# Causal masks of attention: from mask products on TensorE to two VectorE operations, and a rolled loop written out

**Profiler page.** The page is one execution under the profiler, slowest core; times in us unless marked ns, Lnnn a source line. Parts: engine busy times, 40 slices in busy tenths (PEclk is TensorE's granted clock), DMA queues, the critical chain, the costliest instruction groups (busy, mean ns, idle before and its releaser), DMA issues. The chain is left out here.

```text
span 1046.0 us, 13900 instructions
## 1 busy us (share of the span) xinstructions
PE 845.7 (81%) x4837; PEld 470.4 (45%) x4837; DVE 658.1 (63%) x1044; ACT 411.3 (39%) x597; POOL 250.4 (24%) x287
## 2 busy tenths in 40 slices
PE   2545447689999999999899999998857897788764
PEld 0222226456465464564554655644324444444331
DVE  4999981451753726717427447174126999999994
ACT  1343331004435234243253342443525655555552
POOL 4968744001020020020100200200012333333311
PEclk9999999659999998999899999998968999999996
DMA  6334443306013060050050310750031111110000
GB/s 183 92 98 150 142 162 86 66 2 151 11 46 88 11 157 18 3 131 11 24 140 11 93 49 4 217 197 12 11 126 46 51 51 41 61 41 12 20 21 30
DMA packets 43828, 74.84 MB, mean 72 GB/s; under 512 B 9453, under 2 KB 20871, under 8 KB 43639
## 3 DMA queue, kind: packets, MB, share of 16 engines
q1 hardware_dynamic: 38375, 59.85, 19.4%
q0 software_dynamic: 5392, 14.16, 5.3%
HBM read 31.63 MB, written 16.92 MB: 46 GB/s over the span
## 5 line engine op out<-in xcount | busy, mean ns | idle before, releaser
L992 DVE TENSOR_REDUCE attn_part_max<-attn_work 128x1 f32<-128x512 f32 (+3 forms) x384 | 199.8, 551 | 138.7 <-PE attn_work L866 106.5
L955 ACT ACTIVATE attn_probs<-attn_scoresT 128x1024 f32<-128x1024 f32 (+1 forms) x192 | 152.1, 811 | 200.3 <-PE attn_scoresT L915 136.5
L863 PE MATMUL attn_work<-attn_k_stack,attn_q_stack 96*128 96x512 f32 (+3 forms) x384 | 152.2, 444 | 14.4 <-DVE attn_part_max L992 5.5
L838 PE MATMUL attn_work<-xT,attn_w 128*128 128x512 f32 x576 | 147.6, 410 | 5.2 <-issue 3.3
L1375 PE MATMUL feed_gu<-xT,feed_xT 128*128 128x352 bf16 x512 | 94.4, 345 | 43.9 <-DVE feed_gu_sb L1272 43.9
L817 POOL TENSOR_TENSOR attn_attnT<-attn_out_copy,attn_rdenom 128x512 f32<-128x512 f32 x16 | 20.5, 1278 | 456.4 <-DVE attn_rdenom L1024 456.4
L912 PE MATMUL attn_scoresT<-attn_q_stack,attn_k_stack 98*128 98x512 f32 (+3 forms) x384 | 124.7, 401 | 3.1 <-DMA attn_q_stack<-attn_max_rows 2.8
L838 PEld LDWEIGHTS attn_work<-xT,attn_w 128*128 128x128 f32 x576 | 110.6, 197 | 35.8 <-issue 10.2
L863 PEld LDWEIGHTS attn_work<-attn_k_stack,attn_q_stack 96*128 96x128 f32 x384 | 76.6, 206 | 105.6 <-DVE attn_part_max L992 90.7
L1375 PEld LDWEIGHTS feed_gu<-xT,feed_xT 128*128 128x128 bf16 x512 | 52.3, 106 | 82.8 <-DVE feed_gu_sb L1272 51.6
L886 PE MATMUL attn_outT<-attn_probs,attn_v 128*32 128x512 f32 (+3 forms) x768 | 83.5, 507 | 2.6 <-ACT attn_out_copy L966 2.6
(11 more groups left out here) (114 smaller groups left out, 1122.7 us busy)
## 6 DMA issues: line engine op xcount, KB each, us to landing
attn_q_stack<-attn_qk SPq DMA_DIRECT2D x96, 128.0 KB, 3.6
attn_k_stack<-attn_qk POOLq DMA_DIRECT2D x64, 128.0 KB, 4.6
h_scratch<-prep_hid SPq DMA_DIRECT2D x16, 256.0 KB, 2.0
attn_k_stack<-attn_qk SPq DMA_DIRECT2D x32, 128.0 KB, 4.4
attnT_scratch<-attn_attnT SPq DMA_DIRECT2D x16, 256.0 KB, 2.4
feed_attn_in<-attnT_scratch SPq DMA_DIRECT2D x16, 256.0 KB, 3.0
feed_h_in<-h_scratch SPq DMA_DIRECT2D x16, 256.0 KB, 2.7
out_dram<-feed_y SPq DMA_DIRECT2D x16, 256.0 KB, 2.0
```

The source lines that it names most:

```text
L838: mm = pe.matmul(bank[:, :], w[:, y, wp, kc, :], xT[:, xp, kc, b * S + c * C:b * S + (c + 1) * C], start=(m == 0 and kc == 0), stop=(m == ...
L863: mm = pe.matmul(bank[:, 0:nk], q_stack[b][0:3 * HD, h, t * P:(t + 1) * P], k_stack[b][0:3 * HD, h, k0:k0 + nk], start=True, stop=not diag ...
L955: act.activation(probs[:, s % 2, hp * 2:hp * 2 + 2, 0:nq], scoresT[hp][:, :, 0:nq], ACT.Exp, scale=SM_SCALE).then_inc(probs_made, 1)
L992: dve.tensor_reduce(part_max[:, k0 // C, h, t:t + 1], work[u][:, 0:nk], AX_X, ALU.max, negate=True).then_inc(work_free[u], 1)
```

**Timings so far.**

| | before |
|---|---|
| median of 3 runs | 1046.83 us (1046.08 to 1048.26) |
| profiled execution, its own time | 1047.85 us |
| span of its trace | 1046.0 us |
| TensorE matmul busy | 845.7 us (81%) |
| VectorE busy | 658.1 us (63%) |
| ScalarE busy | 411.3 us (39%) |
| mean granted TensorE clock | 0.938 |
| mask products L866 | 256, busy 62.9 us, 246 ns each |
| mask products L915 | 256, busy 58.2 us, 233 ns each |

**Task.**

```python
def attn(x, W_qkv, W_out):                 # x is layernorm(h), (2, 1024, 512)
    qkv = einsum('btc,fc->btf', x, W_qkv)
    q, k, v = split(qkv, 3, axis=-1)       # then 16 heads of 32
    att = einsum('bhqd,bhkd->bhqk', q, k) / sqrt(32)
    att = where(tril(ones((T, T))), att, -inf)
    att = softmax(att, axis=-1)
    out = einsum('bhqk,bhkd->bhqd', att, v)
    return einsum('btc,oc->bto', out.reshape(B, T, C), W_out)
```

**Modification.** The masks become float32 tiles: `mask_keys` is 128 x 512 with the triangle in its last 128 columns, `mask_queries` is 128 x 128. In the maxima pass, the 32 of each piece's 48 score products that reach the diagonal are reduced by one `tensor_tensor_reduce` of VectorE (add the mask, negate, take the minimum over the row) that also writes its result over the bank; the other 16 keep `tensor_reduce`. In the attended steps whose block lies on the diagonal (8 of 12), VectorE adds the mask in place to 128 x 2 x 128 of PSUM for each pair of heads, and ScalarE waits for that in place of TensorE. All 512 mask products go. The hardware loop over the middle groups becomes a Python loop, so its instructions are written out once for each group.

```diff
--- before.py
+++ after.py
@@ -585,8 +585,8 @@
     rdenom = sb("rdenom", [P, C])
     attnT = sb("attnT", [P, 2, C])
     go = sb("go", [P, 1])
-    mask_keys = sb("mask_keys", [P, P], BF16)
-    mask_queries = sb("mask_queries", [P, P], BF16)
+    mask_keys = sb("mask_keys", [P, C])
+    mask_queries = sb("mask_queries", [P, P])
 
     scoresT = [ps(f"scoresT{u}", [P, 2, C]) for u in range(2)]
     outT = ps("outT", [P, C])
@@ -606,6 +606,7 @@
     neg_max_made = sem("neg_max_made")
     max_rows_in = [sem(f"max_rows_in{u}") for u in range(2)]
     scoresT_made = sem("scoresT_made")
+    scoresT_masked = sem("scoresT_masked")
     probs_made = sem("probs_made")
     probs_used = sem("probs_used")
     out_copied = sem("out_copied")
@@ -623,6 +624,8 @@
     STEPS = [(c, j, max(c * C, j * P), (c + 1) * C - max(c * C, j * P))
              for c in range(NC) for j in range((c + 1) * C // P)]
     NS = len(STEPS)
+    DIAGONAL = [j * P >= c * C for c, j, _, _ in STEPS]
+    ND = sum(DIAGONAL)
 
 
     SCORES = [(h, t, k0, min(C, (t + 1) * P - k0)) for h in range(GH) for t in range(QT)
@@ -698,7 +701,7 @@
         half(None, (0, 0, 0))
         half((0, 0, 0), (1, 1, 0), weights=True)
         half((1, 1, 0), (2, 0, 1))
-        with eng.Fori(1, G - 1) as g:
+        for g in range(1, G - 1):
             half((g * 2, 0, g), (g * 2 + 1, 1, g), weights=True)
             half((g * 2 + 1, 1, g), (g * 2 + 2, 0, g + 1))
         half((2 * G - 2, 0, G - 1), (2 * G - 1, 1, G - 1))
@@ -787,7 +790,8 @@
             pool.memset(out, value).then_inc(masks_made, 1)
             pool.wait_ge(masks_made, n + 1)
 
-        pool.affine_select(out=mask_keys[:, :], in_=mask_keys[:, :], compare_op=ALU.is_ge,
+        last = mask_keys[:, C - P:C]
+        pool.affine_select(out=last, in_=last, compare_op=ALU.is_ge,
                            fill=MASKED, base=0, pattern=[[-1, P]], channel_multiplier=1
                            ).then_inc(masks_made, 1)
         pool.wait_ge(masks_made, 6)
@@ -859,12 +863,8 @@
                         pe.wait_ge(masks_made, 7)
                     for k in range(3):
                         pe.wait_ge(stack_in[b][k], stacked(i, b, k))
-                diagonal = k0 + nk == (t + 1) * P
                 mm = pe.matmul(bank[:, 0:nk], q_stack[b][0:3 * HD, h, t * P:(t + 1) * P],
-                               k_stack[b][0:3 * HD, h, k0:k0 + nk], start=True, stop=not diagonal)
-                if diagonal:
-                    mm = pe.matmul(bank[:, nk - P:nk], identb[:, :], mask_keys[:, :],
-                                   start=False, stop=True)
+                               k_stack[b][0:3 * HD, h, k0:k0 + nk], start=True, stop=True)
             else:
                 pe.wait_ge(neg_max_made, i * 3 + 3)
                 mm = pe.transpose(bank[0:GH * QT, 0:P], neg_max_parts[:, c, :, :].rearrange("p h t -> p (h t)"),
@@ -908,12 +908,8 @@
                 pe.wait_ge(probs_made, i * 2 * NS + max(2 * s + hp - 1, 0))
             for h2 in range(2):
                 h = hp * 2 + h2
-                diagonal = j * P >= c * C
                 mm = pe.matmul(scoresT[hp][:, h2, 0:nq], k_stack[b][0:3 * HD + 2, h, j * P:(j + 1) * P],
-                               q_stack[b][0:3 * HD + 2, h, q0:q0 + nq], start=True, stop=not diagonal)
-                if diagonal:
-                    mm = pe.matmul(scoresT[hp][:, h2, 0:P], identb[:, :], mask_queries[:, :],
-                                   start=False, stop=True)
+                               q_stack[b][0:3 * HD + 2, h, q0:q0 + nq], start=True, stop=True)
             mm.then_inc(scoresT_made, 1)
 
         turns(pe, prepare, attend_slot)
@@ -949,7 +945,10 @@
             if s < NS and slot < 2:
                 c, j, q0, nq = STEPS[s]
                 hp = slot
-                act.wait_ge(scoresT_made, i * 2 * NS + 2 * s + hp + 1)
+                if DIAGONAL[s]:
+                    act.wait_ge(scoresT_masked, i * 2 * ND + 2 * sum(DIAGONAL[:s]) + hp + 1)
+                else:
+                    act.wait_ge(scoresT_made, i * 2 * NS + 2 * s + hp + 1)
                 if later(i, 1) or s >= 2:
                     act.wait_ge(probs_used, i * NS + max(s - 1, 0))
                 act.activation(probs[:, s % 2, hp * 2:hp * 2 + 2, 0:nq], scoresT[hp][:, :, 0:nq],
@@ -989,8 +988,14 @@
                     if later(i, 1):
                         dve.wait_ge(neg_max_made, i * 3)
                 dve.wait_ge(work_made, pieces(i, b, n) + 1)
-                dve.tensor_reduce(part_max[:, k0 // C, h, t:t + 1], work[u][:, 0:nk], AX_X, ALU.max,
-                                  negate=True).then_inc(work_free[u], 1)
+                if k0 + nk == (t + 1) * P:
+                    dve.tensor_tensor_reduce(
+                        out=work[u][:, 0:nk], in0=work[u][:, 0:nk], in1=mask_keys[:, C - nk:C], scale=-1.0,
+                        scalar=3.0e38, op0=ALU.add, op1=ALU.min,
+                        accum_out=part_max[:, k0 // C, h, t:t + 1]).then_inc(work_free[u], 1)
+                else:
+                    dve.tensor_reduce(part_max[:, k0 // C, h, t:t + 1], work[u][:, 0:nk], AX_X, ALU.max,
+                                      negate=True).then_inc(work_free[u], 1)
                 if c == NSC - 1:
 
                     dve.wait_ge(work_free[u], in_bank(i, b, n) + 1)
@@ -1023,6 +1028,11 @@
                 cols = slice(k * C // RQ, (k + 1) * C // RQ)
                 dve.reciprocal(rdenom[:, cols], denom_copy[:, cols]).then_inc(rdenom_made, 1)
 
+            if s < NS and slot < 2 and DIAGONAL[s]:
+                dve.wait_ge(scoresT_made, i * 2 * NS + 2 * s + slot + 1)
+                block = scoresT[slot][:, :, 0:P]
+                dve.tensor_tensor(block, block, mask_queries[:, :].unsqueeze(1).to_broadcast([P, 2, P]), ALU.add
+                                  ).then_inc(scoresT_masked, 1)
             if s == NS:
                 for k in range(RQ):
                     reciprocals(NC - 1, k)
```

**Forecast.** TensorE was taken to set attention's pace, with VectorE holding the maxima stretch after the change. Projection masks, loop and ScalarE's wait summed as 1047 - 16 - 5 + 3 = 1029 us, 8 times in 10 between 1008 and 1053 us.

**Outcome.** Faster: a run takes 2.3% less time than it did.

| | before | after |
|---|---|---|
| median, measured side by side | 1046.45 us (1043.06 to 1048.26) | 1021.72 us (1020.7 to 1021.85) |
| ratio, 95% interval | | 0.9765 (0.9739 to 0.9791) |
| span of the trace, profiled execution | 1046.0 us | 1018.8 us |
| TensorE matmul busy | 845.7 us | 804.1 us |
| VectorE busy | 658.1 us | 710.2 us |

The account below looks back on a forecast made before the run.

Parts of the forecast that it names:

- the loop: Turn-over of the hardware loop: writing it out removes the 3.34 us issue wait and most slow products behind it, some 5 us.
- VectorE takes back the gain of the maxima stretch: Maxima stretch: VectorE, 35.9 us of work against TensorE's 33.8, holds it at 38 to 40 us; nearly all gain lost.
- The projection stretch gives 2 us a half: Stretch projecting the next piece: VectorE is free, so 16 mask products off TensorE give about 2 us a half, 16 in all.
- TensorE alone sets the pace before the change: Attention: TensorE sets the pace, busy 23.78 of 25 us in projection and 39.25 of 40 us in the maxima stretch.
- a product costs it 0.13 us everywhere: Attention on TensorE: each mask product costs about 0.13 us, so 64 in each of 8 halves cost 8.3 us a half.
- The 67 us: All 8 halves: what removing the mask products would save on TensorE if nothing else bound, at 8.3 us a half.
- VectorE's new work: Maxima stretch: mask additions of 0.42 us and about 0.1 us more per masked reduction add 3.4 + 3.2 us to VectorE.
- Three microseconds taken back for ScalarE's longer wait at the ends of halves: Ends of halves: ScalarE waits longer, which costs 3 us of the gain.
- The other side: VectorE falls behind, and TensorE's gaps lower its clock: Maxima stretch: gaps lower TensorE's clock, each half grows by 2 us, 1058 us; slower by over 0.2% was given 0.18.

**Why the prediction was right, and where its terms were off.**

The main cause of the measured 24.7 us has two parts. Writing the loop out alone gave 8.6 us (1047.64 to 1039.05 us). The masks gave the rest, about 16 us by the ratios to the kernel before (0.9765 for the whole change, 0.9921 for the loop alone), and nearly all of what the attention stages show of it lies in the stretch in which the next piece's projections are made. There VectorE had little to do (busy 6.0 of 29.4 us) and took its mask work for nothing, and TensorE lost 16 products: 29.36 to 27.58 us in a half. In the stretch in which the row maxima are made, 48 products left TensorE and the stretch did not move: 35.80 against 35.82 us. The other halves say the same. Against the kernel with only the loop written out, the projection stretch is 1.7 to 1.8 us shorter in six of them and 2.6 us in the first (whose first 5 us ran at a clock of 0.67 against 0.57), 13.1 us in all; the maxima stretch is within 0.1 us in all seven; and the last piece attended is 1.7 us faster.

Added up, 8.6 us of the loop (by the medians) and 14.8 us of the masks (by the traces) are 23.4 of the 24.7 us; the rest is less than the executions of one kernel differ by (1043.06 to 1048.26 us before). The forecast came to 16 + 5 - 3 = 18 us: it had the masks 1.2 us too high, the loop 3.6 us too low, and took back 3 us that were never lost.

**VectorE takes back the gain of the maxima stretch (forecast: nearly all of it lost).** Right in its outcome. With the loop written out and no masks at all the stretch took 33.71 us; with all products on TensorE 35.77 us; with all masks on VectorE 35.82 us. What leaves TensorE is worth 2.06 us, what VectorE takes on costs 2.11 us. The two kinds of masks are not alike in this: with only the maxima masks on VectorE the stretch was 34.60 us, 1.2 us shorter than with all products, and it is the attended masks, moved as well, that bring it back to 35.82 us; moved alone they gave 36.06 us. The forecast's reason was that VectorE would be loaded longer (35.9 us) than TensorE (33.8 us) and hold the stretch at 38 to 40 us. That did not come out: after the change VectorE is busy for 31.54 and TensorE for 33.79 of 35.82 us, neither fills the stretch, and each waits for the other at the two banks. The time that TensorE's weight loads stand still for a reduction rose from 11.6 to 16.3 us. Part of the excess is the window: the 40 us looked at were longer than the stretch, which took 38.1 us there, with the low clock in it, and 35.8 us in halves without.

**The projection stretch gives 2 us a half (forecast: 16 us in all).** Right in kind and nearly in size: 1.78 us in the half looked at, and with only the attended masks moved the stretch had already shrunk to 27.64 us. That kernel took 1025.91 us, the one with only the maxima masks moved 1032.38 us.

**TensorE alone sets the pace before the change (forecast from 39.25 of 40 us busy), and a product costs it 0.13 us everywhere.** This step failed for the maxima stretch. When only the reductions were cut to 128 columns and every product stayed, the stretch fell from 35.77 to 33.85 us, and TensorE's busy share was 98% in both. So VectorE's reductions, through the two banks that they must free, held TensorE up already before the change, behind a busy share of 98%. The clue stood beside that share: in the stretch weight loads were busy for 16.93 of the 35.80 us. The Trainium skill, "Perfetto Trace Analysis", section "Identifying the Most-Contended Engine", says that matmul busy time is no good measure of how near TensorE is to its limit, because matmuls are pipelined, and that the busy share of the weight loads is one of the better ones. This case's runs agree: 98% matmul busy against 47% in the loads, and 1.9 us to be had without touching TensorE. The distance between two starts nearly held in the projection stretch, where VectorE has little to do (0.11 us for each of 16 products), but not where it takes turns with VectorE: 0.04 us for each of 48 with full reductions, 0.08 us with short ones. The 67 us that the forecast put on all 512 products "if nothing else bound" were never there to lose: with the loop written out, leaving out all masks gave 32 us (1039.05 to 1006.65 us), of which VectorE's mask work now costs 15 us (1021.72 against 1006.65 us).

**VectorE's new work (forecast: 6.6 us in a maxima stretch).** The duration of a mask addition was near, 437 ns where 0.42 us was taken; the longer durations of a masked reduction were under-sized, about 0.16 us more for a masked reduction of 512 columns (700 and 141 ns against 681 ns) where 0.1 us was taken. But the sum was too high as a load: the busy time of the stretch rose by 3.4 us (28.14 to 31.54 us), as the records of instructions that follow each other without a wait overlap. With the maxima masks alone on VectorE its busy time rose by 1.4 us for 32 masked reductions (28.15 to 29.54 us), 0.04 us each.

The prediction did not count the first half inside the loop, which fell from 72.24 to 69.74 us because its clock no longer fell to 0.51 and 0.80 between 400 and 410 us. That these 2.5 us are the loop's doing is not shown, and one run speaks against it: in the kernel with only the maxima masks on VectorE, which has no loop, the clock fell to 0.50 between 535 and 540 us, at the same place of a later half, and that half took 2.6 us longer than its twin (71.16 against 68.59 us). So this part of the gain may be luck. The Trainium skill, "Runtime: NRT & Kernel Launch", section "Instruction fetch mechanics", says that a taken branch to a target outside the two pages at hand makes the sequencer fetch that page before it goes on. The 3.34 us gap, gone without the branch, agrees with this; no run here looked at the fetch itself.

**Three microseconds taken back for ScalarE's longer wait at the ends of halves.** They did not appear. The tail of the half behind the last reduction is 1.75 us before and after, and the last piece attended, with nothing beside it, is 1.7 us faster.

**The other side: VectorE falls behind, and TensorE's gaps lower its clock.** It did not happen in the changed kernel. In the maxima stretch the granted clock is 1.00 although TensorE's busy time fell to 33.79 of 35.82 us, and no slice of 5 us between 235 and 695 us shows less. The kernel with only the maxima masks moved shows that the fear had ground: its drop came at the start of a maxima stretch, behind 5 us in which TensorE was busy for 4.10 (clock 0.93).

One part of the gain belongs to no term: the feed stage took 280.7 us after and 285.4 us before in the profiled executions, with the same code. In the eight profiled kernels it took between 280.7 and 285.4 us. The windows view of the feed stage and of its first 30 us, before and then after:

```profile
760.58:1046.00 285.42, 212.38 (x1072) 113.54 (x1072) 231.53 (x272) 146.11 (x181) 81.47 (x82) 0.89 0.14 46
760.58:790.00 29.42, 18.86 (x59) 10.11 (x60) 6.69 (x16) 9.01 (x16) 4.55 (x11) 0.74 0.40 125
```

```profile
738.06:1018.80 280.74, 206.71 (x1057) 112.01 (x1072) 231.49 (x272) 146.10 (x181) 81.18 (x82) 0.91 0.14 46
738.06:768.00 29.94, 17.62 (x63) 9.57 (x64) 8.38 (x17) 11.37 (x20) 5.29 (x13) 0.83 0.41 132
```

The work of the other engines is the same (VectorE 231.5 us in both), and the granted clock is higher after. How much of the 4.7 us is in the medians is not known: the profiled executions differ by 27.2 us, the medians by 24.7 us. That the time at which the stage begins decides this was not tested, and stays open. So does what holds the maxima stretch at 33.85 us once the reductions are short; TensorE's weight loads still stand still for a reduction there for 9.2 us, where it was 11.6 us with full ones.

**What to carry to other kernels.**

Moving work off the busiest engine pays where the receiving engine is idle, and nearly nothing where the two already hand buffers to each other: split the stage into such stretches and give each its own sum. Here that points at a mixture that was not tried: the maxima masks on VectorE, and of the attended masks only those in the projection stretch. By an estimate from the stretches of the single kernels, 27.64 + 34.60 us against 27.58 + 35.82 us, it would save 1.2 us a half more. A matmul busy share near 100% does not show that TensorE sets the pace; shortening the partner's work alone, here reductions over 128 columns in place of up to 512, tells it in one run. A hardware loop of few, long iterations can cost more than its idle gap, when TensorE's clock falls behind the gap.

**What the runs showed of the hardware.**

- The one taken turn-over of the loop cost TensorE 3.34 us of waiting for issue. The granted clock then stood at 0.50 from 510 to 515 us; 13 products took 5.86 us there, where 24 took 5.72 us without the loop.
- Two nearly equal stretches of light work at 395 us (TensorE busy 3.78 of 5 us in the kernel before and 4.12 with the loop written out, both at a clock of 1.00) were followed by 0.51 in the first and 1.00 in the second. In a kernel without the loop, that with only the maxima masks on VectorE, 4.10 of 5 us busy at a clock of 0.93 were followed by 0.50. That gives or takes about 2.5 us and shows up as a gain of whatever moved it.
- Making VectorE's reductions shorter took 1.9 us off a stretch in which TensorE was busy for 98% of the time, and left that share at 98%.
- `tensor_tensor_reduce` runs as two VectorE instructions. For 128x512 float32 with the result written over PSUM it takes 700 ns and then 141 ns to read the accumulator, where the accumulator read of the feed stage's fused operation takes 83 ns. As the records overlap, 32 of them raised VectorE's busy time by only 1.4 us over plain reductions.
